# Attention scores: one mask matmul per bank and batch, later heads and key groups added as operand differences

**Profiler page.** One profiled execution on the slowest core, in us unless ns is written; L12 is line 12 of the kernel. 1 busy time (PEld: TensorE's weight loads), 2 busy tenths in 40 slices (PEclk: granted clock), 3 DMA queues, 4 the chain that ended last, 5 costly groups with the idle time before them and its releaser, 6 DMA issues.

```text
span 177.5 us, 2905 instructions
## 1 busy us (share of the span) xinstructions
PE 152.6 (86%) x926; PEld 83.6 (47%) x929; DVE 136.9 (77%) x341; ACT 101.8 (57%) x176; POOL 90.7 (51%) x177
## 2 busy tenths in 40 slices
PE   4786888999999999999997999989857595898572
PEld 0565525445455555564534455444434154475451
DVE  1697897965985988989979985936389979889922
ACT  2312668743763563564563476367775779599750
POOL 3652835429449518792491600401054896889710
PEclk9999999999999999999999999999999879699999
DMA  5789970000000000000000000000000000010011
GB/s 170 110 277 349 357 296 4 0 4 0 4 2 2 0 6 0 0 2 2 4 2 0 0 6 0 0 2 6 0 0 0 0 2 0 21 44 30 30 59 59
DMA packets 7678, 8.19 MB, mean 46 GB/s; under 512 B 1136, under 2 KB 7280, under 8 KB 7664
## 3 DMA queue, kind: packets, MB, share of 16 engines
q1 hardware_dynamic: 7232, 7.62, 13.8%
q10 hardware_dynamic: 432, 0.39, 0.7%
HBM read 6.90 MB, written 1.05 MB: 45 GB/s over the span
## 4 chain that ended last, share of the span: by engine, by line
PE 57%; DVE 22%; ACT 7%; issue 6%; POOL 5%; DMA 2%; DVEq 0%; POOLq 0%; ACTq 0%
PE ps_pv L966 8%; PE ps_max L939 7%; PE ps_exp L952 7%; PE ps_exp L953 6%; PE ps_max L940 6%; PE ps_b L926 4%; DVE wg_raw L787 3%; PE ps_max L1072 3%; PE ps_a L876 2%; PE ps_exp L1074 2%; DVE xn L714 2%; DVE xn L629 2%; DVE hmx L794 2%; DMA X<-in_x 2%; PE ps_b L1094 2%
## 5 line engine op out<-in xcount | busy, mean ns | idle before, releaser
L497 ACT ACTIVATE PT<-ps_exp 128x512 f32<-128x512 f32 x64 | 37.9, 595 | 27.8 <-PE ps_exp L953 27.8
L663 DVE TENSOR_REDUCE mx<-ps_max 128x4 f32<-128x512 f32 x64 | 43.0, 686 | 11.0 <-PE ps_max L940 10.4
L939 PE MATMUL ps_max<-mask_q,id_b 128*128 128x512 bf16 x64 | 24.5, 383 | 1.7 <-DVE mx L663 1.7
L952 PE MATMUL ps_exp<-mask_k,id_b 128*128 128x512 bf16 x64 | 24.3, 380 | 0.1
L953 PE MATMUL ps_exp<-QA,KZ 128*128 128x512 f16 x64 | 24.3, 379 | 0.0
L940 PE MATMUL ps_max<-KZ,QA 128*128 128x512 f16 x64 | 24.3, 379 | 0.0
L378 POOL TENSOR_SCALAR var<-mv 128x1 f32<-128x1 f32 x8 | 1.8, 223 | 35.7 <-DVE mv L709 35.7
L444 POOL TENSOR_TENSOR wu_raw<-wg_raw,lnw_bc 128x1024 f32<-128x1024 f32 (+1 forms) x8 | 17.8, 2223 | 2.8 <-DVE wg_raw L787 2.8
L966 PE MATMUL ps_pv<-PT,V 128*32 128x512 f32 x128 | 17.0, 605 | 0.5 <-ACT PT L497 0.5
L1072 PE MATMUL ps_max<-wgT,xqT 128*128 128x512 bf16 x29 | 10.6, 445 | 5.9 <-DVE wg_raw L787 5.7
L939 PEld LDWEIGHTS ps_max<-mask_q,id_b 128*128 128x128 bf16 x64 | 6.3, 98 | 15.8 <-issue 6.3
(11 more groups left out here) (168 smaller groups left out, 343.3 us busy)
## 6 DMA issues: line engine op xcount, KB each, us to landing
wg_raw<-in_L_ffn_w_gate SPq DMA_DIRECT2D x1, 1024.0 KB, 10.2
wu_raw<-in_L_ffn_w_up SPq DMA_DIRECT2D x1, 1024.0 KB, 11.7
wd_raw<-in_L_ffn_w_down SPq DMA_DIRECT2D x1, 1024.0 KB, 11.4
out<-Y SPq DMA_DIRECT2D x8, 128.0 KB, 1.7
X<-in_x SPq DMA_DIRECT2D x1, 768.0 KB, 8.4
C<-in_ctx SPq DMA_DIRECT2D x1, 768.0 KB, 10.2
lnw_bc<-in_L_ffn_ln_weight SPq DMA_DIRECT2D x1, 512.0 KB, 9.8
X<-in_x SPq DMA_DIRECT2D x2, 128.0 KB, 3.3
```

The source lines that it names most:

```text
L497: a.activation(PT[:, e % 8, :], ps_exp[:, e % 2, :], ACT.Exp, scale=SC).then_inc(exp_done, 1)
L663: v.reduce_max(mx[:, b % 2, :, pl], ps_max[:, n % 2, :].rearrange("p (j k) -> p j k", j=NJ), AX_X).then_inc(max_read, 1)
L939: mm(dst, id_b[:, :], mask_q[:, b, :].unsqueeze(1).to_broadcast([P, NJ, P]), start=True, stop=False)
L952: mm(dst, id_b[:, :], mask_k[:, b, :].unsqueeze(1).to_broadcast([P, NR, P]), start=True, stop=False)
```

**Starting point.**

| what | value |
|---|---|
| time, median of 3 runs | 180.3 us (179.55 to 180.37) |
| profiled execution, span | 177.5 us |
| TensorE busy | 152.6 us, 86%, 926 matmuls |
| TensorE weight loads | 83.6 us, 47% |
| VectorE busy | 136.9 us, 77% |
| ScalarE busy | 101.8 us, 57% |
| GpSimd busy | 90.7 us, 51% |

**Task.**

```python
def _L0_xattn_ref(X, encoder_output, causal_mask, padding_mask, Wq, bq, ...):
    B, LQ, LKV = (4, 128, 128)
    HID, H, G = (256, 32, 8)
    HD = HID // H
    ...
    scores = jnp.einsum('bgrqd,bgkd->bgrqk', q, k) / jnp.sqrt(jnp.float32(HD))
    scores = jnp.where(causal_mask[None, None, None, :, :], -jnp.inf, scores)
    scores = jnp.where(padding_mask[:, None, None, None, :], -jnp.inf, scores)
    w = jax.nn.softmax(scores, axis=-1)
    out = jnp.einsum('bgrqk,bgkd->bgrqd', w, v)
    ...
    return out @ Wo.T + bo
x = x + _L0_xattn_ref(_layernorm(x, axis=-1), ctx_2048, ...)
x = x + _L0_ffn_ref(_layernorm(x, axis=-1), ...)
```

**Modification.** In the banks for the maxima, bank `h` (of 2) now belongs to key half `h` for the whole batch. Its first head (`r == 0`) is computed as before, with the mask. For heads 1 to 3 a single matmul adds `(Q[r] - Q[r-1]) K` to what stands in the bank, after VectorE has read it. The banks for the exponentials do the same over the key groups `j`, with `(K[j] - K[j-1]) Q`. GpSimd makes both differences (`QD`, `KD`), 768 fp16 elements on each partition, once per batch. The order of heads and groups is now interleaved over the halves, `PT` grows from 8 to 16 tiles, and both `pv` calls of a batch stand in neighbouring steps at the end of its exponentials. The copy `mh` is gone: TensorE transposes the maxima in fp32, and ScalarE scales them. `Y` shares the memory of `C`.

```diff
@@ -112,10 +112,11 @@
         QA = sb("QA", [P, NBUF, PL, P], F16)
         KZ = sb("KZ", [P, NBUF, NHH, NJ, P], F16)
         V = sb("V", [P, B, NG, Q], F32)
+        QD = sb("QD", [P, 2, NHH, NR - 1, P], F16)
+        KD = sb("KD", [P, NBUF, NHH, NJ - 1, P], F16)
         mx = sb("mx", [P, 2, NJ, PL], F32)
-        mh = sb("mh", [P, 2, NJ * PL], F16)
         mT = sb("mT", [NJ * PL, 2, P], F16)
-        PT = sb("PT", [P, 8, HALF], F32)
+        PT = sb("PT", [P, 16, HALF], F32)
         OT = sb("OT", [P, 2, HALF], F32)
         rden = sb("rden", [P, NR, NJ, NHH], F32)
         at = sb("at", [P, 2, H], F32)
...
@@ -366,12 +367,20 @@
                 g.tensor_copy(dst[:, :, :, HD:2 * HD], dst[:, :, :, 0:HD])
                 g.tensor_tensor(dst[:, :, :, 2 * HD:3 * HD], src, dst[:, :, :, 0:HD], ALU.subtract).then_inc(q_split, 1)
 
-            def half_max(b):
-                pool.wait_ge(max_read, 8 * b + 8)
-                if b >= 2:
-                    pool.wait_ge(b_full, b_use["m", b - 2] + 1)
-                g.tensor_scalar(mh[:, b % 2, :], mx[:, b % 2, :, :].rearrange("p j n -> p (j n)"),
-                                1.0 / MSCALE, None, ALU.mult).then_inc(m_half, 1)
+            def query_steps(f):
+                pool.wait_ge(a_free, a_use("qt", f) + 1)
+                if f >= 2:
+                    pool.wait_ge(max_full, 8 * (f - 2) + 8)
+                q = QA[:, f % NBUF, :, :].rearrange("p (h r) k -> p h (r k)", h=NHH)
+                g.tensor_tensor(QD[:, f % 2, :, :, :].rearrange("p h r k -> p h (r k)"),
+                                q[:, :, P:NR * P], q[:, :, 0:(NR - 1) * P], ALU.subtract).then_inc(qd_ready, 1)
+
+            def key_steps(f):
+                _, _, free, uses = front("kt", f)
+                pool.wait_ge(free, uses + 1)
+                k = KZ[:, f % NBUF, :, :, :].rearrange("p h j k -> p h (j k)")
+                g.tensor_tensor(KD[:, f % NBUF, :, :, :].rearrange("p h j k -> p h (j k)"),
+                                k[:, :, P:NJ * P], k[:, :, 0:(NJ - 1) * P], ALU.subtract).then_inc(kd_ready, 1)
 
             def norm2_scale(b):
                 pool.wait_ge(stats2, b + 1)
...
@@ -395,10 +404,10 @@
 
             def step(t, i):
                 f = t + 1
-                if i == 0 and 0 <= t - 1 < B:
-                    half_max(t - 1)
                 if i == 0 and 0 <= f < B:
                     split_k(f)
+                if i == 2 and 0 <= t < B:
+                    key_steps(t)
                 if i == (4 if t == 0 else 2) and 0 <= t and f + 2 < B:
                     norm1_scale(f + 2)
                 if i == 3 and 1 <= f < B:
...
@@ -417,6 +426,9 @@
                         ternary_w(n)
                 if i == 5 and 0 <= t - 3 < B:
                     norm2_scale(t - 3)
+                kind, q = FRONT_AT.get((t, i), (None, None))
+                if kind == "qt":
+                    query_steps(q)
 
             norm1_scale(0)
             g.memset(q_st[:, :, :, :, :].rearrange("p a b c d -> p (a b c d)").bitcast(F32), 0.0).then_inc(bufs, 1)
...
@@ -492,9 +504,9 @@
 
             def exp_bank(e):
                 act.wait_ge(exp_full, e + 1)
-                if e >= 8:
-                    act.wait_ge(pv_full, (e - 8) // 4 + 1)
-                a.activation(PT[:, e % 8, :], ps_exp[:, e % 2, :], ACT.Exp, scale=SC).then_inc(exp_done, 1)
+                if e >= 16:
+                    act.wait_ge(pv_full, 2 * (e // 8 - 2) + e % 2 + 1)
+                a.activation(PT[:, e % 16, :], ps_exp[:, e % 2, :], ACT.Exp, scale=SC).then_inc(exp_done, 1)
 
             def evac_o(b):
                 act.wait_ge(pv_full, 2 * b + 2)
...
@@ -512,7 +524,7 @@
                     act.wait_ge(wsc_ready, 1)
                 if b >= 2:
                     act.wait_ge(m_land[b % 2], 16 * (b // 2))
-                a.activation(mT[:, b % 2, :], b_h[0:NJ * PL, 0:P], ACT.Copy).then_inc(b_free, 1)
+                a.activation(mT[:, b % 2, :], ps_b[0:NJ * PL, 0:P], ACT.Copy, scale=1.0 / MSCALE).then_inc(b_free, 1)
 
             def abs_sum(k):
                 act.wait_ge(in_ffn[k], 16)
...
@@ -656,10 +668,11 @@
                 v.tensor_tensor(dst[:, :, :, 2 * HD:3 * HD], src, dst[:, :, :, 0:HD], ALU.subtract).then_inc(q_split, 1)
 
             def max_bank(n):
-                b, pl = n // 8, n % 8
+                b, h, r = n // 8, n % 2, n % 8 // 2
+                pl = NR * h + r
                 dve.wait_ge(max_full, n + 1)
-                if pl == 0 and b >= 2:
-                    dve.wait_ge(m_half, b - 1)
+                if n % 8 == 0 and b >= 2:
+                    dve.wait_ge(b_full, b_use["m", b - 2] + 1)
                 v.reduce_max(mx[:, b % 2, :, pl], ps_max[:, n % 2, :].rearrange("p (j k) -> p j k", j=NJ), AX_X).then_inc(max_read, 1)
 
             def weight_scales():
...
@@ -900,8 +913,8 @@
 
             def m_T(b):
                 b_ready("m", b)
-                pe.wait_ge(m_half, b + 1)
-                last = T.transpose(b_h[0:NJ * PL, 0:P], mh[:, b % 2, :], id_h[:, :])
+                pe.wait_ge(max_read, 8 * b + 8)
+                last = T.transpose(ps_b[0:NJ * PL, 0:P], mx[:, b % 2, :, :].rearrange("p j n -> p (j n)"), id_f[:, :])
                 if b == WSLOT - 1:
                     pe.wait_ge(abs_done, 3)
                     last = mm(ps_b[:, 256:259], ones_f[:, :], wsum[:, :], start=True, stop=True)
...
@@ -927,35 +940,44 @@
                 last.then_inc(b_full, 1)
 
             def max_scores(n):
-                b, pl = n // 8, n % 8
+                b, h, r = n // 8, n % 2, n % 8 // 2
                 bf = b % NBUF
-                if pl == 0:
+                if n % 8 == 0:
                     pe.wait_ge(a_free, a_use("qt", b) + 1)
                     _, _, free, uses = front("kt", b)
                     pe.wait_ge(free, uses + 1)
+                if n % 8 == 2:
+                    pe.wait_ge(qd_ready, b + 1)
                 if n >= 2:
                     pe.wait_ge(max_read, n - 1)
-                dst = ps_max[:, n % 2, :]
-                mm(dst, id_b[:, :], mask_q[:, b, :].unsqueeze(1).to_broadcast([P, NJ, P]), start=True, stop=False)
-                mm(dst, QA[:, bf, pl, :], KZ[:, bf, pl // NR, :, :].rearrange("p j k -> p (j k)"),
-                   start=False, stop=True).then_inc(max_full, 1)
+                dst = ps_max[:, h, :]
+                keys = KZ[:, bf, h, :, :].rearrange("p j k -> p (j k)")
+                if r == 0:
+                    mm(dst, id_b[:, :], mask_q[:, b, :].unsqueeze(1).to_broadcast([P, NJ, P]), start=True, stop=False)
+                    mm(dst, QA[:, bf, NR * h, :], keys, start=False, stop=True).then_inc(max_full, 1)
+                else:
+                    mm(dst, QD[:, b % 2, h, r - 1, :], keys, start=False, stop=True, skip_group_check=True).then_inc(max_full, 1)
 
             def exp_scores(e):
-                b, gi = e // 8, e % 8
+                b, h, j = e // 8, e % 2, e % 8 // 2
                 bf = b % NBUF
-                h, j = gi // NJ, gi % NJ
-                if gi == 0:
+                if e % 8 == 0:
                     pe.wait_ge(m_land[b % 2], 16 * (b // 2 + 1))
+                if e % 8 == 2:
+                    pe.wait_ge(kd_ready, b + 1)
                 if e >= 2:
                     pe.wait_ge(exp_done, e - 1)
-                dst = ps_exp[:, e % 2, :]
-                mm(dst, id_b[:, :], mask_k[:, b, :].unsqueeze(1).to_broadcast([P, NR, P]), start=True, stop=False)
-                mm(dst, KZ[:, bf, h, j, :], QA[:, bf, NR * h:NR * h + NR, :].rearrange("p r k -> p (r k)"),
-                   start=False, stop=True).then_inc(exp_full, 1)
+                dst = ps_exp[:, h, :]
+                queries = QA[:, bf, NR * h:NR * h + NR, :].rearrange("p r k -> p (r k)")
+                if j == 0:
+                    mm(dst, id_b[:, :], mask_k[:, b, :].unsqueeze(1).to_broadcast([P, NR, P]), start=True, stop=False)
+                    mm(dst, KZ[:, bf, h, 0, :], queries, start=False, stop=True).then_inc(exp_full, 1)
+                else:
+                    mm(dst, KD[:, bf, h, j - 1, :], queries, start=False, stop=True, skip_group_check=True).then_inc(exp_full, 1)
 
             def pv(u):
                 b, h = u // 2, u % 2
-                pe.wait_ge(exp_done, 4 * u + 4)
+                pe.wait_ge(exp_done, 8 * b + 7 + h)
                 if h == 0 and b >= 2:
                     pe.wait_ge(pv_read, b - 1)
 
...
@@ -1034,8 +1056,8 @@
                     o_T(t - 2)
                 if kind == "qt":
                     q_T(f)
-                if (e - 1) % 4 == 3 and 0 <= e - 1 < 8 * B:
-                    pv((e - 1) // 4)
+                if 0 <= e - 1 < 8 * B and (e - 1) % 8 >= 6:
+                    pv(2 * ((e - 1) // 8) + (e - 1) % 8 - 6)
                 if t == -1 and i == 5:
                     pe.wait_ge(in_wo, 16)
                     for o in range(KB):
```

(6 more changed lines are left out.)

**After the run.** The kernel now needs 5.4% more time.

The changed kernel took 191.24 us (median; 188.49 to 191.7) beside 180.33 us before: a ratio of 1.054, 95% interval 1.046 to 1.061. It is slower by about 10 us. Some executions of a kernel are slower than its others at the same work, so each ratio here compares the fast runs alone and is not the quotient of two medians. The profiled execution took 190.81 us with a span of 189.0 us.

The account below looks back on a forecast made before the run. The prediction took TensorE to set the pace through the middle of the attention before the change, and VectorE to bind first after it. Its sum was 180.3 - 5 - 3.5 + 1.5 = 173.3 us, between 168 and 179.

Parts of the forecast that it names:

- The removed work: Mask matmuls on TensorE in the attention: 96 of 128 dropped, at most 18.6 us gone if nothing else came to bind.
- VectorE will bind first: From 36.5 to 106.5 us VectorE is busy 59.7 of 70 us, so this stretch can give at most 10.3 us.
- all of that work stays: VectorE's 59.7 us of busy time from 36.5 to 106.5 us was taken to remain after the change.
- The half of VectorE's idle time that was to come back, 5 us: From 36.5 to 106.5 us, in-order waits between TensorE and VectorE leave about half of the 10.3 us as gain.
- The cost of a difference: On GpSimd, each difference of 768 elements takes an estimated 1.7 to 2.2 us, 3.4 to 4.4 us for both per batch.
- The term of 1.5 us for lateness and for operations stretched by GpSimd: In slots with weight rounding query differences come just in time, and VectorE and GpSimd overlap more: 1.5 us lost for both.
- The strongest way to the other side: GpSimd delivers query differences some 1.5 us late, TensorE stands at eight batches' second head, 12 us lost: 183 us; slower 0.09.
- The ends: First batches and end of the attention, where ScalarE's exponentials and weight transposes alternate with TensorE: about 3.5 us gained.
- The part behind: The feed-forward part after the attention: its time unchanged.

**Why the prediction was wrong.**

The change drops 96 of 128 mask matmuls on TensorE, adds two differences a batch on GpSimd, and gathers the two `pv` calls. The forecast was 173.3 us (168 to 179), faster; the time was 191.24. It took 8.5 us off for the matmuls and put 1.5 us back for GpSimd. Measured, by ratios of the kernel before: without the GpSimd work the change gained 1.0%, 1.9 us; with it the kernel is 5.4%, 9.7 us, slower, so the GpSimd work costs 11.6 us where 1.5 were allowed.

**The main cause.** At five slot boundaries GpSimd's query difference (1.64 us) runs beside VectorE's weight clip, which grows from 0.68 us to 1.7 to 2.0. The clip (a tensor-scalar of 128x1024 on the feed-forward weights) stands right in front of the normalise of the attention output, and TensorE may transpose the maxima only after that. TensorE, whose `pv` had stood at this place and was moved away, idles there for 2.4 to 2.9 us, its granted clock falls, and for a part or all of the next 5 us the matmuls run at half speed (the granted clock is 0.50 to 0.77 in the mean). The stretch with these boundaries, six slots, takes 89.6 us instead of 76.6. What shows it: without the GpSimd work the kernel took 178.18 us; with that work in the kernel before, its `pv` at the old place, three of six clips were stretched just so, the clock stayed at 1.00 and the six slots lost 4.1 us instead of 13.1; with all the work, but the clip moved three steps on, 174.37; with the clip left stretched and TensorE merely kept busy in four of the gaps by matmuls that nobody reads, 183.22. The last shows that most of the loss is the clock's: in those four slots it gave back 8.2 of the 11.0 us that moving the clip gives.

**The removed work: right as a bound, too high as a gain.** At most 18.6 us of mask matmuls were to go from the chain. They left, and TensorE's share of the chain fell from 57% to 36%, but others took the place: the gain was 1.0% without the GpSimd work, and 2.3% with it where the clip is moved in both kernels.

**"VectorE will bind first": right, but its work was taken as fixed.** The step "all of that work stays" held in instructions, not in time: its busy time rose from 136.9 to 144.2 us. The half of VectorE's idle time that was to come back, 5 us, did not come even without GpSimd's share: that kernel's six slots took 77.2 us against 76.6 before, since the clip and the normalise still held TensorE up at the boundary for 8.4 us in all, and behind one of these waits the clock fell (0.66 over 5 us). With the clip moved they took 73.6, so 3.0 us of the 5 are to be had. In that kernel VectorE is 96% busy from 66 to 98 us and does bind.

**The cost of a difference: right.** An estimated 1.7 to 2.2 us each; measured 1.64 and 1.69 on average. GpSimd did stay below the pace of the others.

**The term of 1.5 us for lateness and for operations stretched by GpSimd: this is the step that failed.** It named the overlap of VectorE and GpSimd, but was put down without asking which VectorE operations meet the differences and what waits behind them. The lateness cost nothing; the stretching did. The six clips alone grew by 5.9 us against the kernel before (10.0 from 4.1), but what they cost was set by their place, between the last maximum and an operation that TensorE waits for, and by the clock behind the wait: 16.0 us in six slots between the clip at its place and the clip moved. The trace of the kernel before had shown such stretching already: `xn` of 128x256, 0.40 us at its shortest, takes 0.87 us beside a GpSimd tensor-tensor:

```profile
90.77 0.73 POOL L346 TENSOR_TENSOR xb<-X,bo_bc 128x256 f32<-128x256 f32 x1
90.78 0.87 DVE L714 TENSOR_SCALAR xn<-X,mv,rs 128x256 f32<-128x256 f32 x1
```

The Trainium skill, SBUF — State Buffer, Who interferes with whom, states that VectorE in a two-port mode and GpSimd share a port pair that one of them holds for its whole instruction while the other blocks, that `tensor_scalar` can enter such a mode, and that `tensor_reduce` never contends. By that rule a clip that starts behind the difference waits until it is done, and the reduction of a bank to its maxima does not; the traces agree, 1.7 to 2.0 us beside 0.68 for the clip, and 684 ns after beside 686 ns before for the reduction.

**The strongest way to the other side: wrong mechanism.** It had GpSimd deliver each query difference late, with TensorE standing at the second head, and 183 us. In the list of TensorE's waits from 36.5 to 120 us GpSimd does not appear; 12.6 us are for the normalise.

**Not in the sum at all:** the moved `pv`, and TensorE's clock. With `pv` spread again over the slot the kernel took 184.42 us, though the clips were as long as ever and a call took 1.92 us instead of 1.06; its clock was 1.00 from 45 to 120 us. How much the move costs by itself was not isolated.

**The ends: about right.** 3.5 us were forecast for the first batches and the end of the attention; the first slot gained 1.5 us and the end 1.0. The part behind, forecast as unchanged, took 0.9 us more.

**What to carry to other kernels.**

Before adding a long operation on GpSimd, list what VectorE runs at the same moment and what waits behind it: a stretched operation costs its place on the chain, not its share of the busy time. Work that is taken from or moved within a busy TensorE may have been what filled a wait for another engine; look at what stands in its place, since an idle gap of some 2.5 us here was paid for again by a lower clock in the 5 us behind it. When a change comes out slower, try moving the colliding operation before giving the change up: here two changed lines turned a loss of 5.4% into a gain of 3.0% (1.6 to 4.5%).

**What the runs showed of the hardware.**

- Waits of 2.4 to 2.9 us on TensorE were each followed by some 5 us at a mean granted clock of 0.50 to 0.77, with TensorE busy all through them. In the 5 us ahead of the end of each wait, TensorE had been busy for 1.9 to 2.0 us. With the clip moved, waits of at most 1.3 us left the clock at 1.00. Between the two the runs don't agree: without the GpSimd work a wait of 1.41 us was followed by 5 us at 0.66, while one of 1.67 us left the clock at 1.00.
- A VectorE tensor-scalar of 128x256 that takes 0.40 us at its shortest took 1.69 beside a GpSimd tensor-tensor of 1.65 us; one of 128x1024 took 2.0 instead of 0.68. GpSimd pays too: its 128x64 cast behind the difference took 0.70 us in four slots of the changed kernel and 0.24 with the clip moved. Where the clip started 0.1 us ahead of the difference (two cases, with the GpSimd work in the kernel before), it kept its 0.68 us and the difference took 2.08 instead of 1.64.
- Eight matmuls with 32 output rows each, spread over four strips of 32 output rows, took 1.06 us; over two strips 1.92 us at the same clock.
